# Edge attributes in loads of eight tiles placed by DVE, edge features in loads of four, and 97 rows of q a load

## The chip, the cores and the metric

The kernel runs on one core of a Trainium2 chip. The metric is the device time of one execution in microseconds (us); the median of the runs shown is 3797.7 us.

## The reference

Four graph layers over 3125 nodes and 103125 edges, each with a pre-norm and a residual, run one after the other: an APPNP layer of ten hops, three GCN layers, a transformer-like attention layer, and a message-passing layer. The change touches the last two. In the attention layer each edge takes q of its target, and k and v of its source plus a term from its 32 edge attributes:

```
qi = q[tgt]
kj = k[src] + e            # e = edge_attr @ We
vj = v[src] + e
alpha = sum(qi * kj) / sqrt(C)      # softmax over the edges of one target
agg = segment_sum(a[:, :, None] * vj, tgt)
```

In the last layer each edge computes `relu(concat(edge_feat, hid[src]) @ W1 + b1)` from 64 edge features, and these messages are averaged by target.

## The kernel before

The edges are sorted by target and cut into `T1 = 403` tiles of `TE = 256` edges. A block is 64 targets (`J2 = 49` blocks). The attention stage walks `V2 = 451` visits; a visit is one pair of a tile and a block. The order of all work is written out by hand: every engine has its own unrolled loop over the visits, and semaphores join them.

**stage_attend_tables** makes, from the node rows, a table `q_all` of 97 rows (64 for the node row, 32 for the edge attributes, one for the constant; `XW = 97`) by 50 groups of 128 columns, a group for one block and two heads. GpSimd clears the rows 96 to 127 first (L1350), and ScalarE and DVE wait for that (`s_zero`) before they fill the rest. SyncE (SP) then writes it to DRAM as `q_table`, `[JPAD, 128, 128]`, in seven stores (L1343): six of eight groups, one of two. GpSimd adds bias rows to the node tables at the stage's end (L1358 to L1362). The stage ends at a barrier of all engines.

**stage_attend** then runs, per visit v:

- SP loads the edge attributes of tile v into a ring of 64 tiles, `rows[:, v % RT, :, 64:96]` (L1509, two runs of 128 bytes for each of 128 rows), with a semaphore for each of eight ring places, and the block's q into one of eight `qT` buffers (L1522, 128 rows of 512 bytes). The first q load waits for all seven stores (`q_out`). DVE waits for them too, ahead of its `split` in step 3.
- GpSimd gathers the 256 node rows of tile t from `row_table` by two indirect DMAs (L1532) into `rows[..., 0:64]`. It may be eight tiles ahead of TensorE: it waits for `k_turned`, which TensorE raises after L1558.
- Two tiles of each 16 are not gathered but picked by one-hot matmuls (L1585, `picked`); SP loads for these the transposed attributes (L1512) and the source indices (L1517).
- TensorE turns tile t (L1558), scores the visit with the one-hot penalty (L1566) and `qT` (L1569), turns the exponentials of the visit before the last (L1577), and sums them with the rows (L1593).
- DVE takes the row maximum (L1679), makes one-hots (L1652), joins the running maximum (L1685, L1690, L1699), adds into the accumulator (L1696), and makes one-hots for the picks (L1705).
- ScalarE copies the turned tile (L1610), the turned exponentials (L1615) and does the exponentials (L1620, L1621).

**stage_messages** is built alike: SP loads the edge features of tile t, 128 rows of 512 bytes, into one of eight buffers `ef` (L1996), when TensorE has done tile t - 8; every eighth tile it also loads source indices. GpSimd gathers (L2011), TensorE multiplies (L2043), DVE adds the gathered rows (L2141), ScalarE applies the relu (L2086), TensorE sums by target (L2059).

Of the kernel before, what the change touches and what calls it, by code (L numbers as in the profile page):

```python
# [20 lines left out]
D = 64  # L21
# [80 lines left out]
def along(v, k):  # L102

    return v.unsqueeze(1).to_broadcast([P, k, v.shape[1]])
# [1125 lines left out]
def landed(t, each=1):  # L1230

    return (t // R + 1) * (16 * each)


def before(t):

    return -(-(T1 - t % R) // R) * 16


class Walk:  # L1240
# [35 lines left out]
AG = 16  # L1276
AHOT = 8
KEPT_LOADS, STREAM_LOADS = 16 * (J1 // 4 + 1), 16 * (J1 // 4 + 8)

# [26 lines left out]
def stage_attend_tables(nc, m, keep, s_in, x_out, q_out, w_in, w1, w2, w3, bp, bb2, b3, g2, b2, b1, x_t, q_t):  # L1306

    with ExitStack() as ctx:
# [18 lines left out]
        @block.sync  # L1327
        def _(sp):
            sp.dma_start(x_t.rearrange("a p d -> p a d"), hn).then_inc(x_out, 16)
            for i, row in enumerate((bp, bb2, b3)):  # L1330
                sp.dma_start(rows[:, i * D:(i + 1) * D], row.partition_broadcast(P)).then_inc(w_in, 16)
            sp.wait_ge(s_zero, 1)
            for half in range(2):
                part = slice(half * D, (half + 1) * D)
                for i, w in enumerate((w1, w2, w3)):
                    sp.dma_start(pair_w[part, i * P + half * D:i * P + (half + 1) * D], w).then_inc(w_in, 16)
                for i, col in enumerate((g2, b2, b1)):
                    sp.dma_start(cols[part, i:i + 1], col.unsqueeze(1)).then_inc(w_in, 16)
            for g in range(NG):
                sp.wait_ge(x_taken0, g + 1)  # L1340
                sp.wait_ge(x_taken1, g + 1)
                j = slice(2 * GROUP * g, 2 * GROUP * g + 2 * len(chunks(g)))
                sp.dma_start(q_t[j, :, :].rearrange("j p n -> p j n"), q_all[:, j, :]).then_inc(q_out, 16)  # L1343
            sp.wait_ge(w_in, WEIGHTS_IN)

        @block.gpsimd
        def _(po):
            po.memset(pair_w, 0.0).then_inc(s_zero, 1)
            po.wait_ge(s_zero, 1)
            po.memset(q_all[D + DE:P, :, :], 0.0).then_inc(s_zero, 1)  # L1350
            po.wait_ge(s_zero, 2)
            po.iota(downI, pattern=[[0, 1]], base=-CENTER, channel_multiplier=-1).then_inc(s_zero, 1)
            po.wait_ge(s_zero, 3)
            po.wait_ge(m.max_in, 6)
            po.partition_all_reduce(gall, gm, P, bass.bass_isa.ReduceOp.max).then_inc(m.max_out, 1)
            po.wait_ge(m.max_out, 6)
            po.wait_ge(w_in, WEIGHTS_IN)
            po.tensor_tensor(h, h, along(rows[:, 0:D], NCH), ALU.add).then_inc(s_zero, 1)  # L1358
            po.wait_ge(s_zero, 4)
            po.tensor_tensor(xs, xs, along(rows[:, D:2 * D], NCH), ALU.add).then_inc(s_zero, 1)  # L1360
            po.wait_ge(s_zero, 5)
            po.tensor_tensor(xs, xs, h, ALU.add)  # L1362
# [35 lines left out]
        @block.scalar  # L1398
        def _(act):
            act.wait_ge(s_zero, 2)  # L1400

            def copy_hT(g):
                n = nodes_in(g)
                act.wait_ge(turned, g + 1)
                wait(act, q_done, g - 1)
                nc.scalar.copy(hT[g % 2][:, 0:n], m.PB[g % 2][0:D, 0:n]).then_inc(copied, 1)

            def take_q(g):
                n = nodes_in(g)
                act.wait_ge(x_done, g + 1)  # L1410
                j = slice(2 * GROUP * g, 2 * GROUP * g + n // BD)
                nc.scalar.copy(q_all[0:XW, j, 0:BD], m.PB[4 + g % 2][0:XW, 0:n].rearrange("p (j d) -> p j d", d=BD)).then_inc(x_taken0, 1)

            for g in range(NG + 2):
                if g < NG:
                    copy_hT(g)
                if g >= 2:
                    take_q(g - 2)

        @block.vector  # L1420
        def _(dve):
# [9 lines left out]
            dve.tensor_reduce(gm, hn.rearrange("p a d -> p (a d)"), op=ALU.max, axis=X, apply_absolute_value=True).then_inc(m.max_in, 1)  # L1431
            dve.wait_ge(s_zero, 2)
            for g in range(NG + 1):
# [13 lines left out]
def stage_attend(nc, m, keep, x_out, q_out, ea, ea_t, src, x_t, q_t):  # L1447
# [4 lines left out]
    with ExitStack() as ctx:  # L1452
# [26 lines left out]
        keyI = more(2 * TE).bitcast(I32)  # L1479
        hot = [more(TE).bitcast(F16) for _ in range(AHOT)]  # L1480
        hn = m.node(2)
        table = m.node(1).rearrange("p a d -> p (a d)").bitcast(F16).rearrange("p (a s d) -> p a s d", a=NCH, s=2)
# [13 lines left out]
        acc_ready = sem("av_acc")  # L1496
        key_ready, hot_ready, hot_used, h_copied = m.key_ready, m.hot_ready, m.hot_used, m.h_copied
        landed_x, key_landed = m.w_landed[2:4], m.w_landed[0]
        block = ctx.enter_context(nc.Block())

        @block.sync
        def _(sp):
            own = Walk(nc, m, "block", mybir.EngineType.SP)
            for v in range(V2):
                if v < T1:
                    wait(sp, k_turned, v - R + 1)
                    wait(sp, summed, v - RT + J2)
                    tile = ea[v:v + 1, :, :].rearrange("t p n -> p (t n)").rearrange("p (s c) -> p s c", s=2)
                    sp.dma_start(rows[:, v % RT, :, D:D + DE], tile).then_inc(m.landed_e[v % R], 16)  # L1509
                    if picked(v):  # L1510
                        sp.wait_ge(init, 2)
                        sp.dma_start(XF[D:D + DE, v % RT, :], ea_t[v, :, :]).then_inc(landed_x[v % 2], 16)  # L1512
                    if v + 3 in PICKS:
                        q = PICKS.index(v + 3)
                        wait(sp, key_ready, q)
                        edges = src[(v + 3 + AG - 2) * TE:(v + 3 + AG) * TE]
                        sp.dma_start(keyI, edges.partition_broadcast(P)).then_inc(key_landed, 16)  # L1517
                j = own.of(v)
                wait(sp, scored, v - R + 1)
                if v == 0:  # L1520
                    sp.wait_ge(q_out, 16 * NG)
                sp.dma_start(qT[v % R], q_t[bass.ds(j, 1), :, :].rearrange("j p n -> p (j n)")).then_inc(m.landed_q[v % R], 16)  # L1522

# [12 lines left out]
        def _(pe):  # L1536
            pe.wait_ge(init, 1)
            own = Walk(nc, m, "slot", mybir.EngineType.PE)
            for i in range(-1, V2 + 3):
                t = i + 1  # L1540
                if t < T1 and picked(t):
                    q = PICKS.index(t - t % AG)
                    e = (t % AG - (AG - 2)) * TE
                    pe.wait_ge(m.landed_e[t % R], landed(t))
                    pe.wait_ge(landed_x[t % 2], KEPT_LOADS + 16 * (q + 1))
# [6 lines left out]
                elif t < T1:  # L1552
                    n = fetched_before(t)
                    pe.wait_ge(m.landed_g[n % R], landed(n, 2))
                    pe.wait_ge(m.landed_e[t % R], landed(t))
                    wait(pe, k_copied, t - 1)
                    for s in range(2):
                        ins = pe.transpose(psK[t % 2][:, s * P:(s + 1) * P], rows[:, t % RT, s, :], m.ident[:, :])  # L1558
                    ins.then_inc(k_turned, 1)
# [77 lines left out]
        def _(dve):  # L1637
# [18 lines left out]
            def split():  # L1656
# [12 lines left out]
                dve.scalar_tensor_tensor(table[:, :, 1, :], hn, m.scale, table[:, :, 0, :], ALU.mult, ALU.subtract).then_inc(init, 1)  # L1669

            for i in range(-2, V2 + 3):
                if i == 3:
# [24 lines left out]
                if inside:  # L1697
                    dve.wait_ge(max_ready, i + 1)
                    dve.tensor_scalar(nmj, nm[s3], 0.0, None, ALU.add).then_inc(s_small, 1)  # L1699
                for q, a in picks_of_step(i + 2):  # L1700
                    n = q * NCH + a
# [241 lines left out]
def stage_messages(nc, m, keep, w1, w_out, b_out, o_in, ef_t, src, g_t):  # L1943

    with ExitStack() as ctx:
# [8 lines left out]
        G = [halves(take(2 * D)) for _ in range(R)]  # L1954
        ef = [take(P) for _ in range(R)]
        M = take(RT * 2 * MW).rearrange("p (t s c) -> p t s c", t=RT, s=2)
# [29 lines left out]
        def _(sp):  # L1986
# [3 lines left out]
            for t in range(T1):  # L1990
                if t == GP:
                    sp.dma_start(keep["w_o"][0:D, :], w_out[D:HC, :]).then_inc(o_in, 16)
                    sp.dma_start(keep["w_o"][D:P, :], w_out[0:D, :]).then_inc(o_in, 16)
                    sp.dma_start(keep["b_o"], b_out.partition_broadcast(P)).then_inc(o_in, 16)
                wait(sp, m_done, t - R + 1)
                sp.dma_start(ef[t % R], ef_t[t:t + 1, :, :].rearrange("t p e -> p (t e)")).then_inc(m.landed_e[t % R], 16)  # L1996
                if t % GP == 0 and on_pe(t + 2 * GP - 2):
# [18 lines left out]
        def _(pe):  # L2016
# [7 lines left out]
            for i in range(V2 + 2):  # L2024
                t = i
                if t < T1:
                    pe.wait_ge(m.landed_e[t % R], before(t) + landed(t))
                    if t >= 2:
# [5 lines left out]
                    if on_pe(t):  # L2034
                        q = chains().index(t - t % GP)
                        pe.wait_ge(h_copied, Q0 + q + 1)
                        pe.matmul(both, ef[t % R], w_s, start=True, stop=True)
                        for s in range(2):
# [3 lines left out]
                    else:  # L2042
                        pe.matmul(both, ef[t % R], w_e, start=True, stop=True).then_inc(m_done, 1)  # L2043
                for q, a in chunks_of_step(i):
# [272 lines left out]
```

## Time and profile before

| | |
|---|---|
| median of 3 runs | 3797.7 us (3792.49 to 3800.04) |
| profiled execution, its own time | 3791.15 us |
| its span | 3789.3 us |
| busy PE, DVE, ACT, POOL | 76%, 56%, 43%, 43% |
| attention stage, about | 1388 to 2687 us |
| messages stage, about | 2750 to 3756 us |

A busy share is the mean over stages with different limits. The DMA share of a view is the mean over the core's 16 DMA engines, so one engine that works alone shows as a sixteenth, 6.25%. "Issue" times in the SP rows are the times at which SP hands a DMA over, not those at which it lands. PE is TensorE, POOL GpSimd, ACT ScalarE.

### The profile page before, as it was taken

What the parts mean: (1) busy time and instruction counts of PE and PEld (TensorE: products, weight loads), DVE (VectorE), ACT (ScalarE), POOL (GpSimd) and SP (SyncE); (2) the same over time, 40 slices, a digit from 0 to 9 for tenths busy, and PEclk for the clock granted to TensorE, in tenths of its full rate; (3) what the DMA queues carried; (4) which work ended last, traced back from release to release, by engine and by line L of the source; (5) the groups of instructions that cost most, each with busy time, mean ns of one, the idle gap of its engine ahead of it and who ended that gap; (6) DMA issues with size and microseconds to landing.
All of it is one profiled execution on the core that took longest, in us unless ns stands there. A gap on an engine that the chain in (4) does not pass through costs nothing. (4 is left out here: it accounts for less than half of the span.)

```text
span 3789.3 us, 71345 instructions
## 1 busy us (share of the span) xinstructions
PE 2892.5 (76%) x18128; PEld 1920.3 (51%) x18128; DVE 2105.7 (56%) x7555; ACT 1641.0 (43%) x4717; POOL 1620.6 (43%) x1672
## 2 busy tenths in 40 slices
PE   3777777999868847777777777778757777777778
PEld 2666654555434425565555565557633443444446
DVE  6999985666621435555555555557744443444442
ACT  1888861333300014444444444445534444444455
POOL 2321111444400045555555555551066666666660
PEclk6999998999989967889888889899768888888885
DMA  1222222556699822222222222221022222222220
GB/s 32 90 90 90 89 81 76 192 194 208 206 396 383 328 65 56 61 61 61 60 61 61 60 60 62 61 62 48 17 61 64 65 63 62 65 64 62 64 63 14
DMA packets 420367, 374.80 MB, mean 99 GB/s; under 512 B 175224, under 2 KB 343384, under 8 KB 420024
## 3 DMA queue, kind: packets, MB, share of 16 engines
q1 hardware_dynamic: 371672, 323.52, 26.3%
q0 software_dynamic: 43072, 45.83, 5.6%
q8 instruction: 173, 2.83, 0.3%
q10 hardware_dynamic: 5280, 1.23, 0.1%
q14 instruction: 170, 1.39, 0.1%
HBM read 284.37 MB, written 86.00 MB: 98 GB/s over the span
## 5 line engine op out<-in xcount | busy, mean ns | idle before, releaser
L1532 POOL DMA_INDIRECT big<-row_table,src x710 | 676.6, 953 | 522.7 <-PE banks L1558 193.6
L2011 POOL DMA_INDIRECT big<-message_table,src x610 | 618.9, 1015 | 399.3 <-DVE big L2141 170.4
L1593 PE MATMUL banks<-big 128*128 x1804 | 321.7, 307 | 289.9 <-issue 174.5
L1593 PEld LDWEIGHTS banks<-big 128*128 128x128 f32 x1804 | 290.7, 217 | 404.7 <-issue 378.6
L2050 PE MATMUL banks<-big 128*128 128x512 f16 x1225 | 389.0, 435 | 5.1 <-DVE big L2129 5.1
L506 PE MATMUL banks<-work 128*128 128x226 f16 x1197 | 312.6, 261 | 103.9 <-ACT banks L537 44.0
L1696 DVE SCALAR_TENSOR_TENSOR big<-big,banks 128x97 f32 x451 | 142.6, 316 | 429.9 <-remote 337.8
L870 PE MATMUL banks<-big,work 128*128 128x512 f16 (+1 forms) x1750 | 345.6, 355 | 17.0 <-DVE work L1007 17.0
L2141 DVE TENSOR_TENSOR big<-banks,big 128x128 f32<-128x128 f32 x305 | 87.5, 287 | 471.8 <-remote 269.5
L1569 PE MATMUL banks<-big 97*128 x902 | 337.9, 460 | 4.9 <-issue 4.2
L507 PE MATMUL banks<-work 128*128 128x200 f16 x1197 | 300.8, 251 | 0.0
L508 PE MATMUL banks<-work 128*128 128x200 f16 x1197 | 298.8, 250 | 0.0
L930 POOL TENSOR_TENSOR work<-work 128x400 f16<-128x400 f32 x196 | 180.2, 947 | 262.7 <-DVE work L999 213.8
L2147 DVE TENSOR_SCALAR big<-big 128x512 f16<-128x512 f16 x1225 | 286.7, 288 | 0.4
L2059 PEld LDWEIGHTS banks<-big 128*64 128x64 f32 x1804 | 167.0, 161 | 223.9 <-issue 223.1
L1615 ACT COPY big<-banks 128x256 f32<-128x256 f32 x451 | 168.4, 373 | 258.3 <-PE banks L1577 182.1
L2043 PE MATMUL banks<-big 128*128 128x128 f32 x610 | 167.3, 361 | 134.7 <-DVE big L2141 62.5
L2086 ACT ACTIVATE big<-big 128x128 f32<-128x128 f32 x305 | 94.2, 309 | 399.4 <-issue 140.9
L2092 ACT ACTIVATE big<-iotaH,rel 128x64 f32<-128x64 f16 x902 | 258.8, 335 | 5.2 <-DVE big L2106 3.6
L449 POOL COPY work<-work 128x100 f16<-128x100 f16 x120 | 106.4, 893 | 361.1 <-DVE work L472 342.0
L1082 PE MATMUL banks<-big,work 128*128 128x512 f16 x900 | 214.2, 402 | 60.2 <-DMA big<-weights_halves 50.5
L1679 DVE TENSOR_REDUCE big<-banks 128x1 f32<-128x256 f32 x451 | 189.3, 420 | 123.9 <-PE banks L1569 80.2
(363 smaller groups left out, 6146.2 us busy)
## 6 DMA issues: line engine op xcount, KB each, us to landing
big<-weights_halves SPq DMA_DIRECT2D x16, 6400.0 KB, 20.9
weights_dense<-work SPq DMA_DIRECT2D x196, 200.0 KB, 1.9
work<-weights_dense SPq DMA_DIRECT2D x196, 200.0 KB, 2.6
weights_halves<-work SPq DMA_DIRECT2D x98, 400.0 KB, 2.7
big<-q_table SPq DMA_DIRECT2D x451, 64.0 KB
big<-in_ef SPq DMA_DIRECT2D x403, 64.0 KB
big<-in_ea SPq DMA_DIRECT2D x403, 32.0 KB
big<-in_src SPq DMA_DIRECT2D x49, 256.0 KB
```

The source lines that it names most:

```text
L506: pe.matmul(to(CW, CW + CAW), rows[:, 0, t, :], cols[:, t, :], start=False, stop=True, skip_group_check=True)
L507: pe.matmul(to(0, CW), rows[:, 1, t, :], cols[:, t, 0:CW], start=False, stop=True, skip_group_check=True)
L508: pe.matmul(to(0, CW), rows[:, 2, t, :], cols[:, t, 0:CW], start=False, stop=True, skip_group_check=True).then_inc(vis_done, 1)
L870: ins = pe.matmul(m.PB[c % 4][:, 0:width(c)], z[k][:, a, :, :], counts[:, a, c * DC:c * DC + width(c)], start=(a == 0), stop=(a == NCH - 1))
L1082: pe.matmul(out, z[l % 2][:, a, :, :], st[buffer(l, c)][:, 0:n // BP, s, a * BP:(a + 1) * BP], start=(a == 0 and s == 0), stop=False)
L1532: po.indirect_dma_start(rows[:, t % RT, s, 0:D], None, x_t.rearrange("a p c -> (a p) c"), bass.IndirectOffsetOnAxis(ap=m.src2[:, s, t:t + ...
L1569: pe.matmul(psS[v % 2], qT[v % R][0:XW, :], XF[0:XW, bass.ds(slot, 1), :].rearrange("p t e -> p (t e)"), start=False, stop=True).then_inc( ...
L1593: ins = pe.matmul(psA, PT[v % 2][:, s * P:(s + 1) * P], rows[:, bass.ds(slot, 1), s, :].rearrange("p t c -> p (t c)"), start=(s == 0), sto ...
L2011: po.indirect_dma_start(G[n % R][:, s, :], None, g_t.rearrange("a p c -> (a p) c"), bass.IndirectOffsetOnAxis(ap=m.src2[:, s, t:t + 1], ax ...
L2050: pe.matmul(psH[q % 2], table[:, a, :, :].rearrange("p s d -> p (s d)"), hot[n % HOT], start=(a == 0), stop=(a == NCH - 1)).then_inc(hot_u ...
L2092: ins = nc.scalar.activation(away[v % 2][:, s, :], m.iotaH[:, 0:BD], ACT.Abs, bias=m.rel2[:, s, v:v + 1], scale=-1.0)
L2147: dve.tensor_scalar(hot[n % HOT], key[q % 2], float(P * a - CENTER), None, ALU.is_equal).then_inc(hot_ready, 1)
```

## The change

The edge attributes lie in DRAM by groups of `EB = 8` tiles, 2048 bytes a row. SP loads a group into one of two buffers `arrived` when DVE has emptied it, and DVE copies tile t to its ring place with a new instruction a step (`place`, four steps ahead of its own step). TensorE waits for DVE's semaphore `ea_ready` instead of the load's. The edge features are loaded by groups of `FB = 4` tiles, 2048 bytes a row, into one of two buffers, each when TensorE has done the group before the last. The stores and loads of q move 97 rows (`XW`) instead of 128, GpSimd's clearing of the other rows (L1350) is gone, and so are the two waits for it.

```diff
-                sp.dma_start(q_t[j, :, :].rearrange("j p n -> p j n"), q_all[:, j, :]).then_inc(q_out, 16)
+                sp.dma_start(q_t[j, 0:XW, :].rearrange("j p n -> p j n"), q_all[0:XW, j, :]).then_inc(q_out, 16)
...
-            po.memset(q_all[D + DE:P, :, :], 0.0).then_inc(s_zero, 1)
...
         @block.scalar
-            act.wait_ge(s_zero, 2)
...
-            dve.wait_ge(s_zero, 2)
...
+        arrived = [more(EB * 2 * DE).rearrange("p (t s c) -> p t s c", t=EB, s=2) for _ in range(2)]
...
                 if v < T1:
-                    wait(sp, k_turned, v - R + 1)
-                    wait(sp, summed, v - RT + J2)
-                    tile = ea[v:v + 1, :, :].rearrange("t p n -> p (t n)").rearrange("p (s c) -> p s c", s=2)
-                    sp.dma_start(rows[:, v % RT, :, D:D + DE], tile).then_inc(m.landed_e[v % R], 16)
+                    if v % EB == 0:
+                        b = v // EB
+                        wait(sp, ea_ready, (b - 1) * EB)
+                        tiles = ea[b, :, :].rearrange("p (t s c) -> p t s c", t=EB, s=2)
+                        sp.dma_start(arrived[b % 2], tiles).then_inc(m.landed_e[b % 2], 16)
                     if picked(v):
                         sp.wait_ge(init, 2)
+                        sp.wait_ge(k_turned, v - R + 1)
+                        wait(sp, summed, v - RT + J2)
                         sp.dma_start(XF[D:D + DE, v % RT, :], ea_t[v, :, :]).then_inc(landed_x[v % 2], 16)
...
-                sp.dma_start(qT[v % R], q_t[bass.ds(j, 1), :, :].rearrange("j p n -> p (j n)")).then_inc(m.landed_q[v % R], 16)
+                sp.dma_start(qT[v % R][0:XW, :], q_t[bass.ds(j, 1), 0:XW, :].rearrange("j p n -> p (j n)")).then_inc(m.landed_q[v % R], 16)
...
-                    pe.wait_ge(m.landed_e[t % R], landed(t))
+                    pe.wait_ge(ea_ready, t + 1)
...
+            def place(t):
+                dve.wait_ge(m.landed_e[t // EB % 2], 16 * (t // EB // 2 + 1))
+                wait(dve, summed, t - RT + J2)
+                dve.tensor_copy(rows[:, t % RT, :, D:D + DE], arrived[t // EB % 2][:, t % EB, :, :]).then_inc(ea_ready, 1)
+            for t in range(2):
+                place(t)
...
+                if i + 4 < T1:
+                    place(i + 4)
...
-                wait(sp, m_done, t - R + 1)
-                sp.dma_start(ef[t % R], ef_t[t:t + 1, :, :].rearrange("t p e -> p (t e)")).then_inc(m.landed_e[t % R], 16)
+                if t % FB == 0:
+                    b = t // FB
+                    wait(sp, m_done, (b - 1) * FB)
+                    sp.dma_start(arrived[b % 2], ef_t[b, :, :].rearrange("p (t e) -> p t e", t=FB)).then_inc(landed_f[b % 2], 16)
```

## Rows read from the trace of the kernel before

**Rows 1.** Busy time by stretch: attention's middle, its tail, messages; last columns clock, DMA share, GB/s.
```profile
1500.00:2500.00 1000.00, 763.74 (x4601) 596.22 (x4599) 544.95 (x2877) 433.25 (x1424) 559.11 (x588) 0.88 0.27 60
2610.00:2670.00 60.00, 56.51 (x391) 45.71 (x390) 51.29 (x273) 35.84 (x117) 0.00 (x0) 1.00 0.15 43
3000.00:3600.00 600.00, 455.95 (x2451) 249.10 (x2451) 250.37 (x1240) 278.98 (x1084) 385.45 (x382) 0.83 0.25 64
```

**Rows 2.** What DVE waited for, 1500 to 2500: total us, times, longest.
```profile
DVE big L1696 <- remote: 288.7, 118, 3.3
DVE big L1696 <- PE banks L1593: 69.5, 82, 2.5
```

**Rows 3.** GpSimd and SP in order of time: start, us, what, idle before.
```profile
1810.92 0.95 POOL L1532 DMA_INDIRECT big<-row_table,src  x1 [1.51 <-remote]
...
1817.05 0.94 POOL L1532 DMA_INDIRECT big<-row_table,src  x1 [1.39 <-PE banks L1558]
...
1823.32 0.95 POOL L1532 DMA_INDIRECT big<-row_table,src  x1 [1.56 <-remote]
...
1815.93 0.70 SPq L1517 DMA_DIRECT2D work<-in_src  x1
```

**Rows 4.** DMAs issued 1500 to 2500, with the queues' packets, MB and share of 16 engines.
```profile
q1 hardware_dynamic: 144400, 39.86, 17.4%
q0 software_dynamic: 18759, 19.25, 9.1%
...
big<-q_table SPq DMA_DIRECT2D x336, 64.0 KB
```

**Rows 5.** DMA issues of the page: KB each, median us to landing.
```profile
big<-q_table SPq DMA_DIRECT2D x451, 64.0 KB
big<-in_ef SPq DMA_DIRECT2D x403, 64.0 KB
big<-in_ea SPq DMA_DIRECT2D x403, 32.0 KB
...
q_table<-big SPq DMA_DIRECT2D x6, 512.0 KB, 3.3
```

**Rows 6.** The two issues at the start and end with odd row counts (109 and 53).
```profile
big<-in_src SPq DMA_DIRECT2D x1, 109.0 KB
...
out_x<-work SPq DMA_DIRECT2D x1, 13.2 KB
```

**Rows 7.** DMA packets from 5.6 to 10.0 us, behind the load of 109 rows.
```profile
DMA packets 104, 0.11 MB, mean 24 GB/s; under 512 B 0, under 2 KB 104, under 8 KB 104
```

**Rows 8.** DMA packets from 3788.00 to 3788.55 us, behind the store of 53 rows.
```profile
DMA packets 39, 0.01 MB, mean 18 GB/s; under 512 B 39, under 2 KB 39, under 8 KB 39
```

**Rows 9.** GB/s in 40 slices of 1366 to 1381 us, the stores of q.
```profile
GB/s 302 285 289 296 149 10 0 0 0 0 171 291 289 289 289 68 19 291 289 289 288 221 0 141 292 289 291 288 97 224 292 288 235 313 285 289 294 288 287 285
```

**Rows 10.** SP's issues of the q stores and of the first q load.
```profile
1364.91 13.52 SPq L1343 DMA_DIRECT2D q_table<-big  x7
...
1390.04 0.38 SPq L1522 DMA_DIRECT2D big<-q_table  x1
```

**Rows 11.** The scoring matmul L1569, two a visit: first visit, busy time by stretch, tail's source view.
```profile
1396.79 1.22 PE L1569 MATMUL banks<-big 97*128 x2
...
1396.00:1441.00 45.00, 8.40 (x16) 3.80 (x16) 0.56 0.23 52
...
L1569 PE MATMUL banks<-big x100: 379/407/478, 2602.3 to 2678.4; 97*128 x100
```

**Rows 12.** GpSimd in the tables stage, in order of time.
```profile
1351.21 5.43 POOL L1350 MEMSET big<- 32x6400 f32 x1
...
1384.36 3.55 POOL L1362 TENSOR_TENSOR work<-work 128x1600 f32<-128x1600 f32 x1
```

**Rows 13.** The DVE copy nearest in shape to the new one.
```profile
1351.50 0.23 DVE L1423 COPY work<-banks 128x64 f32<-128x64 f32 x1 [1.26 <-PE banks L1369]
```

**Rows 14.** Queue of the SP loads in the tail, 2610 to 2640: packets, MB, share.
```profile
q1 hardware_dynamic: 2766, 1.26, 14.8%
```

More of the change, by code:

```diff
@@ L1232, in landed @@
     return (t // R + 1) * (16 * each)
-def before(t):
-    return -(-(T1 - t % R) // R) * 16
 class Walk:
@@ L1277 @@
 AHOT = 8
+EB = 8
+FB = 4
 KEPT_LOADS, STREAM_LOADS = 16 * (J1 // 4 + 1), 16 * (J1 // 4 + 8)
@@ L1349, in _ @@
             po.wait_ge(s_zero, 1)
-            po.memset(q_all[D + DE:P, :, :], 0.0).then_inc(s_zero, 1)
+            po.iota(downI, pattern=[[0, 1]], base=-CENTER, channel_multiplier=-1).then_inc(s_zero, 1)
             po.wait_ge(s_zero, 2)
-            po.iota(downI, pattern=[[0, 1]], base=-CENTER, channel_multiplier=-1).then_inc(s_zero, 1)
-            po.wait_ge(s_zero, 3)
             po.wait_ge(m.max_in, 6)
@@ L1358, in _ @@
             po.tensor_tensor(h, h, along(rows[:, 0:D], NCH), ALU.add).then_inc(s_zero, 1)
+            po.wait_ge(s_zero, 3)
+            po.tensor_tensor(xs, xs, along(rows[:, D:2 * D], NCH), ALU.add).then_inc(s_zero, 1)
             po.wait_ge(s_zero, 4)
-            po.tensor_tensor(xs, xs, along(rows[:, D:2 * D], NCH), ALU.add).then_inc(s_zero, 1)
-            po.wait_ge(s_zero, 5)
             po.tensor_tensor(xs, xs, h, ALU.add)
@@ L1497, in stage_attend @@
         key_ready, hot_ready, hot_used, h_copied = m.key_ready, m.hot_ready, m.hot_used, m.h_copied
+        ea_ready = sem("av_ea")
         landed_x, key_landed = m.w_landed[2:4], m.w_landed[0]
@@ L1554, in _ @@
                     pe.wait_ge(m.landed_g[n % R], landed(n, 2))
-                    pe.wait_ge(m.landed_e[t % R], landed(t))
+                    pe.wait_ge(ea_ready, t + 1)
                     wait(pe, k_copied, t - 1)
@@ L1954, in stage_messages @@
         G = [halves(take(2 * D)) for _ in range(R)]
-        ef = [take(P) for _ in range(R)]
+        arrived = [take(FB * P).rearrange("p (t e) -> p t e", t=FB) for _ in range(2)]
+        landed_f = m.landed_e[2:4]
+        ef = lambda t: arrived[t // FB % 2][:, t % FB, :]
         M = take(RT * 2 * MW).rearrange("p (t s c) -> p t s c", t=RT, s=2)
@@ L2026, in _ @@
                 if t < T1:
-                    pe.wait_ge(m.landed_e[t % R], before(t) + landed(t))
+                    pe.wait_ge(landed_f[t // FB % 2], 16 * (t // FB // 2 + 1))
                     if t >= 2:
@@ L2036, in _ @@
                         pe.wait_ge(h_copied, Q0 + q + 1)
-                        pe.matmul(both, ef[t % R], w_s, start=True, stop=True)
+                        pe.matmul(both, ef(t), w_s, start=True, stop=True)
                         for s in range(2):
@@ L2042, in _ @@
                     else:
-                        pe.matmul(both, ef[t % R], w_e, start=True, stop=True).then_inc(m_done, 1)
+                        pe.matmul(both, ef(t), w_e, start=True, stop=True).then_inc(m_done, 1)
                 for q, a in chunks_of_step(i):
@@ L2300, in ends, with batches @@
         return np.ascontiguousarray(np.pad(v, (0, n * P - len(v)), constant_values=FAR).reshape(n, P).T)
+    def batches(a, n):
+        a = np.pad(a, ((0, -len(a) % n), (0, 0), (0, 0)))
+        return np.ascontiguousarray(a.reshape(-1, n, P, a.shape[-1]).transpose(0, 2, 1, 3)).reshape(len(a) // n, P, -1)
     arrays = dict(
@@ L2305 @@
                                             axis=1).reshape(T0, 3 * TB)),
-        ea=np.ascontiguousarray(np.pad(a["edge_attr_32"], ((0, more), (0, 0))).reshape(T1, 2, P, -1).transpose(0, 2, 1, 3)).reshape(T1, P, -1),
+        ea=batches(np.pad(a["edge_attr_32"], ((0, more), (0, 0))).reshape(T1, 2, P, -1).transpose(0, 2, 1, 3).reshape(T1, P, -1), EB),
         ea_t=np.ascontiguousarray(np.pad(a["edge_attr_32"], ((0, more), (0, 0))).reshape(T1, TE, -1).transpose(0, 2, 1)),
-        ef=np.ascontiguousarray(np.pad(a["edge_attr_64"], ((0, more), (0, 0))).reshape(T1, 2, P, -1).transpose(0, 1, 3, 2)).reshape(T1, P, P),
+        ef=batches(np.pad(a["edge_attr_64"], ((0, more), (0, 0))).reshape(T1, 2, P, -1).transpose(0, 1, 3, 2).reshape(T1, P, P), FB),
         **{k: np.ascontiguousarray(a[k]) for k in WEIGHTS})
```

## The prediction, on record before the change was timed

> **What bounds the kernel now.** I read first the busy time by stretch of the two stages that the change touches, then what DVE waits for, then GpSimd and SP in order of time, and last the DMA queues. In the middle of the attention stage no engine is full: in 1000 us PE is busy 764, DVE 545, GpSimd 559, and the 16 DMA engines 27% [rows 1]. SP issued 336 q loads there, one a visit, so a visit takes 2.98 us [rows 4]. In the tail, where no tile is gathered any more, 50 visits take from 2602.3 to 2678.4 us, 1.55 us each, with PE 94% busy [rows 1, 11]. So the middle is paced by the gathers, not by arithmetic: GpSimd starts a run of four gathers (two tiles) at 1810.92, at 1817.05 and at 1823.32, 6.1 to 6.3 us apart, and sits idle 1.4 to 1.6 us before each [rows 3]. Everyone else waits in that rhythm: DVE stands 288.7 + 69.5 us before L1696 in 336 visits, 1.07 us a visit [rows 2]. The reader is to see that this stage has slack on DVE, SP and the mean DMA engine, and that a change pays only if it shortens GpSimd's rhythm, and hurts only if something new passes 2.98 us a visit or delays the start. Messages are alike, with PE busy 456 of 600 us and GpSimd 385 [rows 1].
>
> **The 97 rows: one DMA engine instead of sixteen.** This is the term that decides. Two DMAs of the kernel move a number of rows that 16 does not divide: 109 rows of 1024 bytes at the start, 53 rows of 256 bytes at the end [rows 6]. Behind the first the trace shows 104 packets in 4.4 us, 42.3 ns apart at 24 GB/s; that is one engine working alone [rows 7]. Behind the second 39 packets come in 0.55 us, 14.1 ns apart at 18 GB/s [rows 8]. The stores of q with 128 rows run at about 290 GB/s, 18 GB/s for each of 16 engines [rows 9]. A DMA of 97 rows should run like those of 109 and 53. The stores have eight groups beside their rows, but with 128 rows and eight groups they reach 290 GB/s, which at 18 to 24 GB/s an engine needs more than eight engines, so it is the rows that are shared out, not the groups.
>
> The Trainium skill ("DMA: Bandwidth & Descriptors", section "Why a DMA increments its semaphore by 16 and not by 1") says that the engines of a copy are the largest number up to 16 that divides the slowest dimension of both sides, and that SP's copies take the lowest-numbered ones. By that rule 97, a prime, gets one engine, always the same, for stores and loads alike, and the sum comes out as below; the trace agrees for 109 and 53 rows and has no store with groups and an odd row count.
>
> Price of a 512-byte packet on one engine: between 14.1 ns (256 bytes) and 42.3 ns (1024) the straight line gives 23.5 ns; the stores at 290 GB/s on 16 engines give 512 x 16 / 290 = 28 ns; the loads of the tail give 14.8% x 16 x 30 us over some 2460 packets of 512 bytes, about 28 ns of engine time each [rows 7 to 9, 14]. I take 25, nearer to the lone engines than to shared traffic, and keep 23.5 and 28.
>
> **(a) Start of attention.** The stores are 6 x 8 x 97 + 2 x 97 = 4850 packets: 121 us on one engine (114 to 136), where they now land 3.3 us after issue [rows 5]. The first is issued at 1364.91 [rows 10]; without the clearing of 5.43 us [rows 12] it comes perhaps 2 us earlier, and packets start about 1 us later: 1364, so all landed at 1485. The first q load waits for that, as do DVE's split and, since the first load of attributes stands behind them on the same engine, DVE's two first copies. The load itself takes 1 us + 97 x 25 ns = 2.43 us: visit 0 is scored at 1489, against 1396.79 now [rows 11]. Not all 92 us count: now 16 matmuls, eight visits, take until 1441 [rows 11], since GpSimd has yet to fill its lead of eight tiles; after, the lead is full by 1485 and visits follow the q loads at 2.88 us (next part), so visit 8 starts at 1489 + 23 = 1512. **+71 us.** The 5.4 us that GpSimd's chain (it ends the stage with L1362, [rows 12]) saves lies inside this wait and is worth nothing.
>
> **(b) The middle.** A q load costs its engine 2.44 us a visit. The engine also has its share of the rest: gathers 9.1% of 1000 us over 336 visits = 0.27 us; of q1's 17.4%, 174 us, the q loads are 336 x 8 x 28 ns = 75 and the attributes (16 packets a visit, some 13 ns each) 70, which leaves 29 us, 0.09 a visit [rows 4]; the new attribute loads 8 packets of 2 KB in eight visits, at 84 ns (twice the 42.3 of 1 KB [rows 7]) 0.08. Sum 2.88 us a visit (2.73 to 3.17) against a rhythm of 2.98. At 25 ns it just fits, eight buffers deep, and costs little: I add 15 us for slips (0 to 50). At 28 ns it doesn't fit; that is rival 1. A gather's share on that engine lands later, but TensorE uses a gather eight tiles on. Should GpSimd's release hang on the landing of its last gather, each pair of tiles would cost up to half a q load, 1.2 us, 177 pairs: 0 to 210 us. I take 0, because the run of 1810.92, whose last gather meets the 256 KB of source indices issued at 1815.93, lasts 6.13 us, no longer than the next [rows 3].
>
> **(c) The tail.** 50 visits now take 76 us [rows 11]. After, some seven q loads are ahead and 42 come at 2.44 us: 103 us. **+27 us.** Below nothing it can't be, above it is 42 x 2.73 = 115, +39.
>
> **(d) DVE's copy.** 403 copies of 128 x 64 floats at 0.23 us [rows 13], 93 us in all, in order between L1699 and the picks' one-hots. Behind each stand the next maximum and through it ACT's exponential and PE. DVE's idle 1.07 us a visit [rows 2] covers it: 0, up to 93 if that cover goes. In the tail, where DVE is 85% busy [rows 1], there is no tile left to place. TensorE's new wait is never late: the copy runs four steps ahead and TensorE already waits for one-hots that DVE makes later. If a load of eight is late, DVE stands with all of its queue; it is issued four to five steps ahead, 12 us.
>
> **(e) The wide loads.** 403 attribute loads of 256 packets become 51 of 128, and 403 feature loads become 101 [rows 5]. The mean DMA engine was a quarter busy, so the relief is worth 0 (down to -5). SP's issues fall, but SP waits for others, not they for it. In messages a load of four is asked for when TensorE is at least four tiles (some 9 us) ahead of need, before seven; the first lands about 1 us later; a burst of 2 KB packets may hold up a gather. I take 0, ends -5 and +15.
>
> **Sum.** 71 + 27 + 15 = 113 on the profiled execution's 3791.15 us: 3904. The median of the runs lies 6.5 us above that execution, so **3910 us**. As a check, the engine's own chain, 1489 + 403 x 2.88 + 48 x 2.44 = 2767, ends 9 us before the other, 2678 + 98 = 2776.
>
> **Rivals.**
> 1. *The engine becomes the bound* at 28 ns: 1489 + 403 x 3.17 + 48 x 2.73 = 2898 for the last visit, +220: 4010 to 4020 us. For it speaks the engine time of a packet in shared traffic, against it the packets of the lone engine.
> 2. *The rows are spread after all* (97 over 16 engines unevenly). Then the start gains the 5.4 us of the clearing, since GpSimd's chain ends the stage, and nothing else moves: 3785 to 3792 us, faster. Against it speak both odd DMAs of the trace. It decides from the point where a q load lands in under 1.5 us.
> 3. *Stores spread by their groups of eight, loads not*: 15 us for the stores, no delay of the start, +27 in the tail, +15: 3798 + 42 - 5 = 3835 us.
> 4. *DVE's copy on the path* with the rows spread: up to 3785 + 93 = 3878 us; where the loads are serial it is hidden in their wait.
>
> **How the numbers follow.** Forecast 0.66 (its own range 3870 to 3950), rival 1 or a slowed gather rhythm 0.22, rival 3 0.04, rival 4 0.02, rival 2 0.06. The range 3865 to 4030 leaves out rivals 2 and 3 and the far end of 1. Under 0.2% this kernel's runs can't tell from none: faster by more 0.05, within 0.02, slower 0.93.
>
> **What the profile would show.** The q stores and loads as a DMA share near 0.06 with 18 to 25 GB/s from 1365 to about 1485, SP's first q load at about 1485 and the first L1569 at 1489, right for (a). In the middle some 336 q loads per 1000 us if (b) holds, about 315 in rival 1 with PE waiting before L1569 for a DMA. In the tail L1569 every 2.4 us. DVE's new copy at 0.15 to 0.25 us with its idle time before L1696 shrunk by as much. Wrong would be a first L1569 before 1400, or a start where it was with a slower middle.

## The result, and the profile after

The changed kernel takes 3901.46 us (median of 8 runs, 3891.25 to 3906.39) against 3795.51 us for the kernel before (8 runs, 3788.27 to 3800.04) on the same chip: ratio 1.0277, 95% interval 1.0261 to 1.0293, some 106 us more. The profiled execution took 3893.82 us with a span of 3892.0 us, 102.7 us longer than the span of before. Forecast were 3910 us, and 3904 for the profiled execution.

The first view is SP in order of time around the start of attention (start, us, what). L1340 is the store of q, L1504 the load of attributes, L1519 the load of q.

```profile
1363.37 108.04 SPq L1340 DMA_DIRECT2D q_table<-big  x7
1471.90 4.16 SPq L1504 DMA_DIRECT2D work<-in_ea  x1
```

Before, the same seven issues took 13.52 us from the start of the first to the end of the last [rows 10]. Now this takes 108.04 us. Both figures join seven issues; the source views of L1343 before and L1340 after give single ones (least, median and longest ns of one). Before, an issue took 0.37 us and SP waited between issues for groups of `q_all` to be filled. Now SP stands 18.15 us in one issue:

```profile
L1343 SPq DMA_DIRECT2D q_table<-big x7: 372/373/853, 1364.9 to 1377.6; - x7
L1340 SPq DMA_DIRECT2D q_table<-big x7: 376/18148/18152, 1363.4 to 1453.3; - x7
```

A store of eight groups is 776 packets; at the 23.5 ns of the DMA view below these take 18.2 us. The first store was issued in 0.38 us, so writing out an issue is not what takes long. The last store has only two groups, 194 packets or 4.6 us, and SP stood just as long in its issue:

```profile
1453.26 18.15 SPq L1340 DMA_DIRECT2D q_table<-big  x1
```

So SP stands until nearly all packets of the store before have passed: at 1471.41 us, when this issue ends, some 4550 packets have (107.1 us at 23.5 ns each), of 4656 of the first six stores. GpSimd ends its share of the tables stage at 1383.35 us, as the next view shows, and then waits for SP at the barrier between the stages: its first gather follows 89.23 us later.

```profile
1379.80 3.55 POOL L1357 TENSOR_TENSOR work<-work 128x1600 f32<-128x1600 f32 x1
...
1472.58 1.19 POOL L1529 DMA_INDIRECT big<-row_table,src  x1 [89.23 <-POOLq L1305]
1474.07 0.94 POOL L1529 DMA_INDIRECT big<-row_table,src  x1 [0.30 <-issue]
```

The DMA view of 1400 to 1460 us shows what SP stood behind: packets of one size at a constant 22 GB/s, 60 us / 2553 = 23.5 ns apart, and 7.2% of 16 engines where one whole engine is 6.25% (by this count packets overlap a little).

```profile
DMA packets 2553, 1.31 MB, mean 22 GB/s; under 512 B 4, under 2 KB 2553, under 8 KB 2553
## 3 DMA queue, kind: packets, MB, share of 16 engines
q1 hardware_dynamic: 2553, 1.31, 7.2%
```

TensorE in order of time, the start of attention (L1566 scores a visit, L1590 sums one):

```profile
1483.66 1.22 PE L1566 MATMUL banks<-big 97*128 x2 [1.85 <-issue]
...
1491.10 1.22 PE L1566 MATMUL banks<-big 97*128 x2 [0.24 <-DMA big<-q_table]
1506.28 1.17 PE L1590 MATMUL banks<-big 128*128 x4 [13.54 <-ACT big L1612]
```

and its tail, where each visit now waits for its q load:

```profile
2743.53 0.69 PE L1566 MATMUL banks<-big 97*128 x2 [0.87 <-DMA big<-q_table]
2745.79 0.69 PE L1566 MATMUL banks<-big 97*128 x2 [0.81 <-DMA big<-q_table]
2748.11 0.69 PE L1566 MATMUL banks<-big 97*128 x2 [0.87 <-DMA big<-q_table]
2750.36 0.69 PE L1566 MATMUL banks<-big 97*128 x2 [0.81 <-DMA big<-q_table]
```

The reader is to see 2.28 us a visit, which is 97 x 23.5 ns, where it was 1.55 us [rows 11]. SP stands in the q loads too, 2.06 us in the median one from 2680 to 2790 us (0.33 us before, from 2603 to 2680):

```profile
L1519 SPq DMA_DIRECT2D big<-q_table x43: 1245/2059/2238, 2679.6 to 2774.8; - x43
```

By stretch (middle, tail, messages; the columns of [rows 1]):

```profile
1500.00:2500.00 1000.00, 759.90 (x4557) 593.74 (x4557) 580.43 (x3201) 431.15 (x1422) 558.59 (x591) 0.87 0.21 55
2720.00:2780.00 60.00, 42.58 (x267) 34.83 (x266) 35.57 (x189) 24.94 (x81) 0.00 (x0) 0.92 0.08 23
3100.00:3700.00 600.00, 454.53 (x2467) 248.25 (x2466) 252.79 (x1250) 281.29 (x1092) 387.66 (x383) 0.83 0.24 65
```

The middle and messages are as they were; in the tail PE is busy 42.6 of 60 us where it was busy 56.5.

The starts of the scoring matmuls (L1569 before, L1566 after) divide the span. "Start" is visit 8, "middle" visit 8 to 402, "tail" 402 to 450, "rest" from there to the end of the span.

| | visit 0 | start | middle | tail | rest |
|---|---|---|---|---|---|
| before | 1396.8 | 1441.2 | 1162.7 | 74.2 | 1111.2 |
| after | 1483.7 | 1521.4 | 1159.5 | 101.5 | 1109.6 |
| difference | +86.9 | +80.1 | -3.2 | +27.3 | -1.6 |

Start and tail make the whole difference: 80.1 + 27.3 - 3.2 - 1.6 = 102.6 us, but for rounding the 102.7 us of the spans.

### The profile page after: what moved, and what is told of

Read it like the earlier page. It is cut to its first block and busy times, and to the rows that moved or that the text cites. A ratio compares the mean times of both kernels' runs of the same rounds, so it can differ in the third digit from the quotient of the medians.

```text
span 3892.0 us, 71140 instructions
## 1 busy us (share of the span) xinstructions
PE 2887.8 (74%) x18128; PEld 1921.0 (49%) x18128; DVE 2145.7 (55%) x7958; ACT 1638.7 (42%) x4717; POOL 1638.0 (42%) x1671
## 5 line engine op out<-in xcount | busy, mean ns | idle before, releaser
L1590 PE MATMUL banks<-big 128*128 x1804 | 321.7, 307 | 288.1 <-issue 147.7
L1590 PEld LDWEIGHTS banks<-big 128*128 128x128 f32 x1804 | 292.9, 219 | 397.5 <-issue 373.2
L1566 PE MATMUL banks<-big 97*128 x902 | 345.0, 469 | 26.2 <-DMA big<-q_table 22.5
L1701 DVE SCALAR_TENSOR_TENSOR big<-big,banks 128x97 f32 x451 | 142.6, 316 | 400.0 <-remote 308.7
L449 POOL COPY work<-work 128x100 f16<-128x100 f16 x120 | 135.9, 1145 | 331.4 <-DVE work L472 312.3
```

The costliest lines, as they stand in the source:

```text
L1566: pe.matmul(psS[v % 2], qT[v % R][0:XW, :], XF[0:XW, bass.ds(slot, 1), :].rearrange("p t e -> p (t e)"), start=False, stop=True).then_inc( ...
L1590: ins = pe.matmul(psA, PT[v % 2][:, s * P:(s + 1) * P], rows[:, bass.ds(slot, 1), s, :].rearrange("p t c -> p (t c)"), start=(s == 0), sto ...
```

## The experiments

My theory was that 97 rows put each q DMA on one DMA engine, which costs twice, before attention and in its tail, and that all else is nearly free. The rivals were: the rows are not it (the wide loads or DVE's copy are), the number of engines is not set by what divides the rows, and DVE's copy is on the path. The kernel before ran beside each set; its median was 3798.36 us beside the first four kernels, 3794.45 beside the next three and 3800.40 beside the last three.

### One row more: 98 rows

The kernel after with 98 rows stored and loaded, and GpSimd's clearing back for rows 96 and 97.

```diff
-                sp.dma_start(q_t[j, 0:XW, :].rearrange("j p n -> p j n"), q_all[0:XW, j, :]).then_inc(q_out, 16)
+                sp.dma_start(q_t[j, 0:98, :].rearrange("j p n -> p j n"), q_all[0:98, j, :]).then_inc(q_out, 16)
...
+            po.memset(q_all[D + DE:98, :, :], 0.0).then_inc(s_zero, 1)
...
-                sp.dma_start(qT[v % R][0:XW, :], q_t[bass.ds(j, 1), 0:XW, :].rearrange("j p n -> p (j n)")).then_inc(m.landed_q[v % R], 16)
+                sp.dma_start(qT[v % R][0:98, :], q_t[bass.ds(j, 1), 0:98, :].rearrange("j p n -> p (j n)")).then_inc(m.landed_q[v % R], 16)
```

> The changed kernel with 98 rows of q a store and a load in place of 97, and GpSimd's clearing back for the rows 96 and 97. One row more is 1% more bytes. If the 97 rows cost their 104 us because a DMA of 97 rows runs on one engine, 98 = 14 x 7 rows run on many: a visit's q load passes in well under 1 us, the first L1566-like scoring matmul starts near 1397 us again, the tail runs at 1.55 us a visit, and the time is 3790 to 3805 us. If the cost is in DVE's copy, the loads of eight tiles or SP's order instead, it stays at 3895 to 3905.

Measured: 3785.19 us, ratio 0.9976 (0.9965 to 0.9987). The expected 3790 to 3805 us was 5 us too high; the wide loads alone, below, gain some 11 us that I had not counted. By the two ratios (1.0277 and 0.9976) one row more takes off some 114 us. The issues of the stores are short again, joined and single:

```profile
1367.56 13.27 SPq L1340 DMA_DIRECT2D q_table<-big  x7
L1340 SPq DMA_DIRECT2D q_table<-big x7: 321/322/687, 1367.6 to 1380.1; - x7
```

Visit 8 starts at 1440.4 and the tail takes 73.8 us. So the loss is neither bytes nor the wide loads nor DVE's copy, all of which this kernel has; it is the number 97. The clearing is back here as well; the kernel with 112 rows below leaves it out and is fast too.

### 97 rows alone

The kernel before with the stores and loads of q cut to 97 rows, nothing else.

```diff
-                sp.dma_start(q_t[j, :, :].rearrange("j p n -> p j n"), q_all[:, j, :]).then_inc(q_out, 16)
+                sp.dma_start(q_t[j, 0:XW, :].rearrange("j p n -> p j n"), q_all[0:XW, j, :]).then_inc(q_out, 16)
...
-                sp.dma_start(qT[v % R], q_t[bass.ds(j, 1), :, :].rearrange("j p n -> p (j n)")).then_inc(m.landed_q[v % R], 16)
+                sp.dma_start(qT[v % R][0:XW, :], q_t[bass.ds(j, 1), 0:XW, :].rearrange("j p n -> p (j n)")).then_inc(m.landed_q[v % R], 16)
```

> The kernel before with only the stores and loads of q cut to 97 rows (the clearing stays). One-engine theory: the whole loss is here, 3890 to 3910 us, that is start +80 and tail +27, with the middle a little slower than in the changed kernel, since the attributes' small packets share the engine (2.30 us of q and some 0.57 of other traffic a visit, still under 2.98). Rival, the wide loads and the copy carry part of the loss: under 3880.

Measured: 3913.79 us, ratio 1.0313 (1.0297 to 1.0329), 4 us above the expected range. The cut alone makes more than the whole loss; visit 8 at 1525.3 us, tail 102.4 us. The rest of the change gives something back: 1.0313 against 1.0277, some 14 us.

### Stores of 128 rows, loads of 97

The kernel after with the stores at 128 rows (and the clearing back).

```diff
-                sp.dma_start(q_t[j, 0:XW, :].rearrange("j p n -> p j n"), q_all[0:XW, j, :]).then_inc(q_out, 16)
+                sp.dma_start(q_t[j, 0:P, :].rearrange("j p n -> p j n"), q_all[0:P, j, :]).then_inc(q_out, 16)
...
+            po.memset(q_all[D + DE:P, :, :], 0.0).then_inc(s_zero, 1)
```

> The changed kernel with stores of 128 rows and the clearing back; only the loads have 97 rows. This parts the start from the tail. One-engine theory: the start is where it was before (first scoring at about 1398 us), the tail still costs 27 us and the middle nothing: 3820 us (3812 to 3832). If the loads alone had held up the start by their backlog, part of the 80 us would stay: over 3850.

Measured: 3815.77 us, ratio 1.0051 (1.0036 to 1.0067). Visit 8 is back at 1442.4 us, the middle takes 1154.2, the tail 104.3. TensorE in the tail:

```profile
2691.65 0.69 PE L1571 MATMUL banks<-big 97*128 x2 [0.62 <-DMA big<-q_table]
2693.91 0.69 PE L1571 MATMUL banks<-big 97*128 x2 [0.81 <-DMA big<-q_table]
2696.22 0.69 PE L1571 MATMUL banks<-big 97*128 x2 [0.77 <-DMA big<-q_table]
```

This parts the two costs: the loads make the tail's 2.28 us a visit and nothing in the middle, the stores make the late start.

### The wide loads alone

The kernel after with q as it was before: 128 rows and the clearing. Beside the two lines of the experiment before, the load:

```diff
-                sp.dma_start(qT[v % R][0:XW, :], q_t[bass.ds(j, 1), 0:XW, :].rearrange("j p n -> p (j n)")).then_inc(m.landed_q[v % R], 16)
+                sp.dma_start(qT[v % R][0:P, :], q_t[bass.ds(j, 1), 0:P, :].rearrange("j p n -> p (j n)")).then_inc(m.landed_q[v % R], 16)
```

> The changed kernel with q as before, 128 rows and the clearing: only the wide loads and DVE's copy are left. My theory: DVE's copy is covered and the DMA relief is worth little, 3790 to 3800 us, ratio 0.998 to 1.001; the changed kernel's middle, 3 us shorter than before over 394 visits, lets me lean to 3793. Rival, the 403 copies at 0.19 us are on the path: up to 3870. Rival, the many small packets had slowed the gathers: 3775 or less.

Measured: 3788.76 us, ratio 0.9971 (0.9962 to 0.9980), visit 8 at 1440.0 us, tail 73.8. The wide loads and the copy together give some 11 us over the kernel before, where I had forecast 0.

### 112 rows, without the clearing

A multiple of 16 that leaves out GpSimd's clearing, since no matmul reads above row 96. Rows 97 to 111 carry whatever lies there.

```diff
-                sp.dma_start(q_t[j, 0:XW, :].rearrange("j p n -> p j n"), q_all[0:XW, j, :]).then_inc(q_out, 16)
+                sp.dma_start(q_t[j, 0:112, :].rearrange("j p n -> p j n"), q_all[0:112, j, :]).then_inc(q_out, 16)
...
-                sp.dma_start(qT[v % R][0:XW, :], q_t[bass.ds(j, 1), 0:XW, :].rearrange("j p n -> p (j n)")).then_inc(m.landed_q[v % R], 16)
+                sp.dma_start(qT[v % R][0:112, :], q_t[bass.ds(j, 1), 0:112, :].rearrange("j p n -> p (j n)")).then_inc(m.landed_q[v % R], 16)
```

> The changed kernel with 112 rows of q a store and a load, seven for each of 16 engines, and still without the clearing; the rows 97 to 111 are moved but never used. GpSimd's chain, which ends the tables stage, is 5.4 us shorter, and attention starts at about 1383 instead of 1388. One-engine theory plus that: 3788 us, ratio 0.9975 to 0.9995 against the kernel before, which would beat both. Rival: what ends the stage becomes something else and the gain is 0 to 2 us.

Measured: 3780.12 us, ratio 0.9961 (0.9946 to 0.9976). It is faster than both kernels, and what the change can be when the row count is right. Visit 8 starts at 1436.3 us. The ratio is below the expected 0.9975 to 0.9995, as the gain of the wide loads was not in it. Its interval overlaps that of the wide loads alone, so the worth of the clearing (forecast at 5.4 us where the stores are spread) can't be told from nothing by these two ratios.

### DVE copies each tile twice

The kernel with 112 rows, and a second copy of each tile into a spare buffer ahead of the real one.

```diff
+                dve.tensor_copy(spare[t % 4], arrived[t // EB % 2][:, t % EB, :, :])
                 dve.tensor_copy(rows[:, t % RT, :, D:D + DE], arrived[t // EB % 2][:, t % EB, :, :]).then_inc(ea_ready, 1)
```

> The 112-row kernel without the clearing, with DVE's copy of each tile done twice (the second into a spare buffer), 403 more copies of 0.19 us, 75 us of DVE time. If DVE's idle time before its accumulation covers the copy, as I hold, the time stays within 5 us of the 112-row kernel. If the copy is on the path, it rises by up to 75 us, and the single copy costs as much.

Measured: 3777.85 us, ratio 0.9954 (0.9940 to 0.9968), against 0.9961 with one copy. The source view of the added line (least, median and longest ns of one):

```profile
L1673 DVE COPY work<-work x403: 182/185/448, 1392.2 to 2587.6; 128x64 f32<-128x64 f32 x135
```

403 more copies, 75 us of DVE time, cost nothing that can be measured. DVE's slack of 1.07 us a visit [rows 2] covers them, as it covers the first ones.

### GpSimd six tiles ahead, not eight

The kernel with 112 rows, and GpSimd's lead over TensorE cut to six tiles. It tests whether the slow first eight visits come from the filling of the lead.

```diff
-                if n >= R:
-                    po.wait_ge(k_turned, FETCHED[n - R] + 1)
+                if n >= 6:
+                    po.wait_ge(k_turned, FETCHED[n - 6] + 1)
```

> The 112-row kernel without the clearing, with GpSimd allowed six tiles ahead of TensorE instead of eight. The start of attention showed TensorE standing 13.5 us while GpSimd issued its first 24 gathers without a pause. If a run of gathers holds back TensorE's semaphores, the shorter first run shortens that stand by 2 x 2.5 us or more, and the middle keeps its rhythm of four gathers in 6.2 us: 3 to 8 us faster. If the lead is what hides the gathers, the middle gets slower by 5 us or more. Rival, no difference: the stand has another cause.

Measured: 3776.09 us, ratio 0.9949 (0.9936 to 0.9963), which can't be told from 0.9961. Where TensorE stands between visits 3 and 4, its gap shrinks from 16.2 to 11.4 us, much as a lead shorter by four gathers, 1.25 us apart, would shorten it (5.0 us). So that stand does hang on the first run of gathers. The middle of the profiled execution is 7 us longer (1165.5 against 1158.6), but that execution took 3784.07 us, 8 us more than the median of this kernel, so it doesn't show a slower middle. Over the medians the total changes by no more than these runs can tell.

### Two engines: 106 rows

98, 112 and 128 all have large divisors up to 16 (14, 16 and 16). 106 is 2 x 53, so its largest is two. The clearing is back, down to row 105. The kernel after with:

```diff
-                sp.dma_start(q_t[j, 0:XW, :].rearrange("j p n -> p j n"), q_all[0:XW, j, :]).then_inc(q_out, 16)
+                sp.dma_start(q_t[j, 0:106, :].rearrange("j p n -> p j n"), q_all[0:106, j, :]).then_inc(q_out, 16)
...
+            po.memset(q_all[D + DE:106, :, :], 0.0).then_inc(s_zero, 1)
...
-                sp.dma_start(qT[v % R][0:XW, :], q_t[bass.ds(j, 1), 0:XW, :].rearrange("j p n -> p (j n)")).then_inc(m.landed_q[v % R], 16)
+                sp.dma_start(qT[v % R][0:106, :], q_t[bass.ds(j, 1), 0:106, :].rearrange("j p n -> p (j n)")).then_inc(m.landed_q[v % R], 16)
```

> The kernel after with 106 rows of q stored and loaded (2 x 53), and the clearing of the rows above 96 back, down to row 105. Theory (a DMA is spread over the largest number of engines, up to 16, that divides its rows: two here): the stores are 50 x 53 = 2650 packets an engine, 2650 x 23.5 ns = 62 us, SP stands some 57 us in their issue, the barrier comes near 1421 instead of 1388, and eight visits in the attention stage runs some 30 us late; a q load is 53 x 23.5 ns = 1.25 us, under the tail's 1.55 us a visit, so the tail stays at 74 us. Total 3820 (3808 to 3835), and a mean rate near 44 GB/s while the stores run. Rival (whatever 16 does not divide goes to one engine): 5300 x 23.5 ns = 125 us of stores, tail at 2.5 us a visit: 3905 to 3920.

Measured: 3824.27 us, ratio 1.0066 (1.0044 to 1.0088). SP in order of time, and the DMA view of 1375 to 1415 us:

```profile
1367.30 58.67 SPq L1340 DMA_DIRECT2D q_table<-big  x7
1426.46 1.89 SPq L1509 DMA_DIRECT2D work<-in_ea  x1
```

```profile
DMA packets 3406, 1.74 MB, mean 43 GB/s; under 512 B 8, under 2 KB 3406, under 8 KB 3406
```

A packet every 40 us / 3406 = 11.7 ns, half of 23.5: two engines. The seven issues take 58.67 us in all (expected 57), the median one 9.87 us where a store's 8 x 53 packets an engine need 10.0:

```profile
L1340 SPq DMA_DIRECT2D q_table<-big x7: 288/9867/10089, 1367.3 to 1416.1; - x7
```

SP's first load comes at 1426.46 (the barrier was expected near 1421), visit 8 at 1476.5, which is 36.5 us later than with 128 rows (expected 30), and the tail is 73.9 us. TensorE waits for no q load there:

```profile
2702.16 0.65 PE L1571 MATMUL banks<-big 97*128 x2
2703.56 0.65 PE L1571 MATMUL banks<-big 97*128 x2
2705.00 0.65 PE L1571 MATMUL banks<-big 97*128 x2
```

A q load of 53 x 23.5 ns = 1.25 us fits under the 1.54 us that a visit of the tail takes on the mean (1.28 us the shortest). That one engine takes all that 16 does not divide is refuted, and the size of the late start follows from packets an engine.

### Which of the wide loads gives the 11 us

Two kernels from the kernel before: one with the attributes alone by groups of eight and DVE's copy, one with the features alone by groups of four.

```diff
+                dve.tensor_copy(rows[:, t % RT, :, D:D + DE], arrived[t // EB % 2][:, t % EB, :, :]).then_inc(ea_ready, 1)
```

```diff
+                    sp.dma_start(arrived[b % 2], ef_t[b, :, :].rearrange("p (t e) -> p t e", t=FB)).then_inc(landed_f[b % 2], 16)
```

The first line stands for the attributes' part of the change as it is shown in the change's diff, the second for the features'.

> The kernel before with the edge attributes alone changed: loads of eight tiles and DVE's copy into the ring; q at 128 rows with its clearing, features as before. The two wide loads together gave 10 us over the kernel before (0.9971). Theory: the gain comes from the attribute loads, 403 x 256 packets of 128 bytes less beside the gathers; 3787 to 3792, visit 8 to visit 402 no longer than before. Rival: the gain is in messages; then 3794 to 3798 here.

> The kernel before with the edge features alone changed: loads of four tiles into one of two buffers. Theory (the gain of the wide loads comes from the attributes): 3793 to 3798, no difference that can be told. Rival (it comes from the features): 3786 to 3790, with the time after the tail of attention shorter by 3 us or more.

Measured: attributes 3790.39 us, ratio 0.9972 (0.9963 to 0.9981); features 3801.24 us, ratio 1.0003 (0.9993 to 1.0013), 3 us above the expected range but level with the kernel before beside it. The gain is the attributes'. They change the number of packets in 1000 us of the middle, 144400 on q1 before [rows 4]:

```profile
q1 hardware_dynamic: 59472, 39.94, 13.9%
q0 software_dynamic: 18816, 19.31, 9.4%
```

They also change SP's work (51 issues, each 0.42 us in the median, for 403 of 0.55 us) and what SP and TensorE wait for; no run parts the packets from these. By which wait 10 us of 3800 come back I can't show: the profiled execution of this kernel has a span of 3789.3 us, the same as the profiled one of before, and its middle takes 1163.5 us against 1162.7. Which executions were profiled may hide it: the one of before took 3791.15 us, 9 us less than the median of before in this set, 3800.40, and that of this kernel 3791.09, near its own median.

## Why the prediction was right, and where it missed

**97 rows on one engine: right,** by the constant 22 GB/s, by one row more that undoes it, and by the 106 rows. The price of a packet was taken as 25 ns. It is 23.5 in the stores and in the tail (2.28 us / 97), the value of the straight line through the lone engines [rows 7, 8]; the loads in shared traffic, 28 ns, were the wrong row to lean on. That figure came from a share of busy time, and the same count gives 7.2% x 16 x 60 us / 2553 = 27 ns for the lone engine, whose packets come every 23.5 ns. The Trainium skill ("DMA: Bandwidth & Descriptors", section "Why a DMA increments its semaphore by 16 and not by 1") has the engines of a copy as the largest number up to 16 that divides the slowest dimension of both sides; the runs agree for 97 (one) and 106 (two), and the fast 98 and 112 don't speak against it.

**(a) Start: +71 forecast, +80 measured. Two terms were mis-sized, and one event was in the wrong place.** The stores take 4850 x 23.5 = 114 us, not 121, so visit 0 is scored at 1483.7, not 1489. The miss is the next step, "the lead is full by 1485". I let GpSimd gather while the stores ran and had only the q load and what hangs on it wait, and in (e) I wrote that SP waits for others, not they for it. In fact SP was 108 us in issuing the stores, so the barrier of all engines came at about 1472 instead of 1388. GpSimd had gathered nothing then. It filled its lead as before, while TensorE stood 13.5 us, and visits 0 to 8 took 37.6 us (before 44.4), not the forecast 23. The two misses, -5 and +15, leave +9. The rows read held no warning of it: the 13.52 us of [rows 10] are mostly SP's waits between issues of 0.37 us. A store of 128 rows puts 64 packets on each engine and one of 97 rows 776 on the only one, and SP stands in the second case alone.

**(b) Middle: +15 forecast (0 to 50), -3.2 measured.** SP issued 338 q loads in the 1000 us, against 336 before [rows 4]. With 23.5 ns the engine's time a visit is 2.28 + 0.27 + 0.09 + 0.08 = 2.72 us, not 2.88, under a rhythm of 1000 / 338 = 2.96. The slips that I added for "just fits" are small or none: with 97 rows alone the middle was 1170.8 us (+8 on before), with the whole change 1159.5 against 1166.2 for the wide loads alone (-7). Nor did a gather's landing behind a q load hold up the next run: the term that I set to 0 (up to 210 us) was 0 within these few us.

**(c) Tail: +27 forecast, +27.3 measured,** and +30.5 in the kernel with stores of 128 rows (104.3 against 73.8 us). Mechanism and sign are right; that the sizes agree is partly luck. The forecast had seven q loads ahead and 42 still to come at 2.44 us; at the measured 2.28 these are 96 us. The 48 visits from 402 on took 101.5 us, room for some 44 loads, so four were ahead and not seven: a price too high and a lead too long nearly cancel. In the trace TensorE starts the first 11 of these visits at the old pace, out of the lead, and the last 37 at 2.28 us each.

**(d) DVE's copy: 0, right.** It takes 0.186 us, not 0.23, and twice of it is still free. The mark that I gave for it was too sharp. DVE's idle before its accumulator add (L1696 before, L1701 after) did not shrink by the copies' 62 us in 1000 (335 x 0.186). It went from 358.2 [rows 2] to 330.6 us, and its busy time rose by 35.5 us:

```profile
DVE big L1701 <- remote: 265.3, 114, 3.1
...
DVE big L1701 <- PE banks L1590: 65.3, 46, 2.3
```

**(e) The wide loads: 0 forecast (-5 to +15), -11 measured.** This step failed beyond its own range. "The mean DMA engine was a quarter busy, so the relief is worth 0" is an average over engines and time. The runs show that attribute loads tile by tile, each of 256 packets of 128 bytes, cost 10 us over the kernel against loads of eight tiles, and that feature loads tile by tile, each of 128 packets of 512 bytes, cost nothing that can be told. Whether it is the packets, SP's issues or the changed waits stays open.

**The sum.** 113 were forecast on the span and 102.7 measured. The start missed by +9, and all but start and tail by -20 (forecast +15 for slips, measured -3.2 and -1.6): slips that did not come and a gain of the attributes that I had not counted, which these two traces can't part. Of the rivals, the engine as a bound at 28 ns, the rows spread after all and the stores spread by their groups are refuted by the views of after; DVE's copy on the path is refuted by the copy made twice.

## What to carry to other kernels

Make the rows of a DMA a multiple of 16 before making them fewer: 97 rows cost 120 us against 112. (98 rows, 14 x 7, were as good here.) Before a transfer is priced as "in the background", look at who issues it. Here SP, standing in the issue of slow stores, reached the next barrier late, and what the other engines would have done meanwhile was lost too. A prime row count can be found by reading the shapes, and its price by packets an engine times the packet's time on a lone engine of the same trace.

## What the runs showed of the hardware that was not expected

- SP stands in the issue of a store until nearly all packets of the one before have passed, where a store puts hundreds of packets on an engine: 18.15 us with 776 on one engine, 9.87 us with 424 on each of two. With 64 or 56 an engine (128 and 98 rows) an issue takes 0.37 and 0.32 us in the median.
- Packets of 512 bytes run 23.5 ns apart on one engine in the stores, and at the same rate (2.28 us for 97) beside the tail's few other transfers.
- While GpSimd issues its first, unbroken run of gathers, TensorE stands before a sum, 13.5 us after and 10.5 before, and goes on 4.7 and 6.3 us after the start of the run's last gather (after: gather at 1501.54, sum at 1506.28, shown above; before: 1417.90 and 1424.19). GpSimd after, then before, and TensorE before:

```profile
1501.54 0.94 POOL L1529 DMA_INDIRECT big<-row_table,src  x1 [0.30 <-issue]
...
1417.90 0.94 POOL L1532 DMA_INDIRECT big<-row_table,src  x1 [0.30 <-issue]
1423.95 0.94 POOL L1532 DMA_INDIRECT big<-row_table,src  x1 [5.11 <-remote]
```

```profile
1424.19 1.17 PE L1593 MATMUL banks<-big 128*128 x4 [10.51 <-issue]
```

TensorE is not alone in this. After the change its scoring of the third visit, starting at 1488.58 us, ends by the trace at 1489.8, and its turning of the first exponentials, starting at 1489.58, at 1490.2. DVE, which waits for the first, and ScalarE, which waits for the second, go on 11 and 15 us later:

```profile
1500.86 0.42 DVE L1684 TENSOR_REDUCE big<-banks 128x1 f32<-128x256 f32 x1 [12.34 <-remote]
1505.76 0.37 ACT L1612 COPY big<-banks 128x256 f32<-128x256 f32 x1 [15.14 <-remote]
```

So what TensorE has done reaches the others late there. A shorter lead shortens the stand and doesn't change the total by more than the runs can tell. The cause stays open: no run took it away by itself.
